# Cross attention in a decoder layer: probabilities transposed in full blocks across heads, values stationary on four column tiles

### Which function is being tuned?

```python
q = apply_rope(proj(query, Wq, bq, Lq), q_cos, q_sin)      # [B, 16, 256, 16]
k = apply_rope(proj(key, Wk, bk, Lk), k_cos, k_sin)        # [B, 16, 77, 16]
v = proj(value, Wv, bv, Lk)
scores = jnp.einsum('bhqd,bhkd->bhqk', q, k) * scale
attn = jax.nn.softmax(scores, axis=-1)
out = jnp.einsum('bhqk,bhkd->bhqd', attn, v)
out = out.transpose(0, 2, 1, 3).reshape(B, Lq, DIM)
return out @ Wo.T + bo
...
x = _layernorm(x + _L0_attn_ref(...))
x = _layernorm(x + _L0_xattn_ref(x, ctx_1024, ctx_1024, ...))
x = _layernorm(x + _L0_ffn_ref(...))
```

### Which lines change?

- Scores of a batch now come chunk by chunk: a unit is 8 heads and 128 rows, both row halves of the first 8 heads first. The 8 heads' 616 probabilities are padded to 640 columns and transposed as five full 128-column blocks, across the borders of heads; a group is four blocks, five groups to a batch, and all transposed probabilities of a batch stay in SBUF (`prT`).
- The values of a batch are laid out by 12 small DMAs (`place_values`) into a tile that matches the blocks (`vbd`). They are stationary, 32 columns for two heads on each of four column tiles; the probabilities are the moving operand, 256 columns. The result is transposed already.
- Denominators are 20 further matmuls against a constant 0/1 matrix. VectorE takes the reciprocal of 128 x 128, four matmuls against another constant spread it over each head's 16 rows, and VectorE multiplies. Separate transposes of the output and their copy are gone; ScalarE copies the numerators instead.
- The second half of the weighing, the denominators and the spreading stand at the beginning of the next step. Values of all batches are kept in a tile of the last stage that is free until then.

```diff
+def value_pieces():
+    pieces = []
+    for h in range(8):
+        at = h * LK
+        while at < (h + 1) * LK:
+            n = min((h + 1) * LK, (at // P + 1) * P) - at
+            pieces.append((h, at // P, at % P, at - h * LK, n))
+            at += n
+    return pieces
+PIECES = value_pieces()
...
-        vcur = sb("vcur", [LK, H, DV])
+        vbd = sb("vbd", [P, DC, 4, 2, 2, DK])
         smax = sb("smax", [P, 4, 8])
-        pr = sb("pr", [P, 4, 8 * LK])
-        prT = sb("prT", [LK, 2, 4, P])
-        denb = sb("denb", [P, TT, H])
-        ob = sb("ob", [P, TT, D])
-        obT = sb("obT", [P, TT, DC, P])
+        pr = sb("pr", [P, 4, KC * P])
+        prT = sb("prT", [P, DC, TT, KC, P])
+        rden = sb("rden", [P, P])
+        num_b = sb("num_b", [P, DC, T])
+        obT = sb("obT", [P, DC, T])
...
+            def place_values(b):
+                after(sp, av_mm, 1, b - 1, 1)
+                for h, i, row, key, n in PIECES:
+                    values = vx[key:key + n, b, :, h, :] if isinstance(b, int) else \
+                        vx[key:key + n, bass.ds(b, 1), :, h, :].rearrange("k b c e -> k (b c) e")
+                    sp.dma_start(vbd[row:row + n, :, h // 2, i - h // 2, h % 2, :], values).then_inc(vbd_in, 16)
...
-                t, c = u // 2, u % 2
+                c, t = u // 2, u % 2
...
-            def probs_T(b, u, s):
-                n = 2 * u + s
-                if s == 0:
-                    after(pe, s_exp, 4, b, u + 1)
-                if n == 0:
-                    after(pe, pt_out, 8, b - 1, 8)
+            def probs_T(b, g):
+                if g < 4:
+                    after(pe, s_exp, 4, b, g + 1)
+                if g == 0:
+                    after(pe, pt_out, GROUPS, b - 1, GROUPS)
                 else:
-                    after(pe, pt_out, 8, b, n)
+                    after(pe, pt_out, GROUPS, b, g)
                 for j in range(4):
-                    k = 4 * s + j
-                    last = nc.tensor.transpose(PT[0:LK, j * P:(j + 1) * P], pr[:, u, k * LK:(k + 1) * LK], ident)
+                    n = 4 * g + j
+                    last = nc.tensor.transpose(PT[:, j * P:(j + 1) * P], pr[:, n // KC, n % KC * P:(n % KC + 1) * P], ident)
                 last.then_inc(pt_mm, 1)
-            def weigh_values(b, u, s):
-                n = 2 * u + s
-                after(pe, pt_out, 8, b, n + 1)
-                if n == 0:
-                    after(pe, vcur_s, 1, b, 1)
-                    after(pe, qT_out, 1, b, 1)
-                if n == 4:
-                    after(pe, o_b, 2, b, 1)
-                for j in range(4):
-                    h = 8 * (u % 2) + 4 * s + j
-                    last = mm(PB[:, h * DV:(h + 1) * DV], prT[:, s, j, :], vcur[:, h, :])
-                last.then_inc(av_mm, 1)
+            def weigh_values(b, c):
+                after(pe, pt_out, GROUPS, b, (3, GROUPS)[c])
+                if c == 0:
+                    after(pe, vbd_in, 16 * len(PIECES), b, 16 * len(PIECES))
+                for d in range(2):
+                    for m in range(4):
+                        last = mm(PB[32 * m:32 * m + 32, c * T:(c + 1) * T],
+                                  vbd[:, c, m, d, :, :].rearrange("p s e -> p (s e)"), prT[:, c, :, m + d, :], d == 0, d == 1)
+                if c == 1:
+                    last.then_inc(av_mm, 1)
+            def denominators(b):
+                for i in range(KC):
+                    for c in range(DC):
+                        for t in range(TT):
+                            n = 32 * (c * TT + t)
+                            last = mm(PT[n:n + 32, 0:P], key_heads[:, i, :], prT[:, c, t, i, :], i == 0, i == KC - 1)
+                last.then_inc(den_mm, 1)
+            def spread_reciprocals(b):
+                after(pe, rden_s, 1, b, 1)
+                for c in range(DC):
+                    for t in range(TT):
+                        last = mm(PT[:, c * T + t * P:c * T + (t + 1) * P], sel[:, c * TT + t, :], rden[:])
+                last.then_inc(rden_mm, 1)
...
+                if Cc:
+                    weigh_values(c, 1)
+                    denominators(c)
                 if Bb:
                     numerators(b, 1)
                 if A:
                     if first:
                         pe.wait_ge(L["qkw"], 32)
                     kq_proj(a, 1, w["aq"], q_mm)
-                if Cc and not A:
-                    weigh_values(c, 3, 1)
                 if Bb:
                     after(pe, o_a, 2, b, 2)
                     transpose_rows(PA, oa).then_inc(oaT_mm, 1)
-                if Cc and A:
-                    weigh_values(c, 3, 1)
+                if Cc:
+                    spread_reciprocals(c)
                 values_in_step_1(3, 4)
                 if Bb:
                     after(pe, oaT_out, 1, b, 1)
@@ -519,9 +576,6 @@
                     if first:
                         pe.wait_ge(projbd_s, DC)
                     features(a, 0)
-                if Cc:
-                    after(pe, o_b, 2, c, 2)
-                    transpose_rows(PB, ob).then_inc(obT_mm, 1)
                 if A:
                     if first:
                         pe.wait_ge(L["cst"], 16)
@@ -534,13 +588,15 @@
                     D_.prep_tensor(pe, 0)
                     D_.prep_tensor(pe, 1)
                 if Cc:
-                    after(pe, obT_out, 1, c, 1)
-                    rows_times(PB, obT, w["xo"]).then_inc(wx_mm, 1)
+                    after(pe, o_b, 1, c, 1)
+                    for t in range(TT):
+                        last = project(PB[:, t * D:(t + 1) * D], lambda d: obT[:, d, t * P:(t + 1) * P], lambda d: w["xo"][:, d, :], DC)
+                    last.then_inc(wx_mm, 1)
                     if not Bb:
                         D_.prep_tensor(pe, 7)
                 if Bb:
                     after(pe, x1_s, TT, b, TT)
-                    after(pe, pt_out, 8, b - 1, 8)
+                    after(pe, o_b, 1, b - 1, 1)
                     if isinstance(b, int) and b == 0:
                         pe.wait_ge(pre_dve, 13)
                     transpose_rows(PT, x1).then_inc(x1T_mm, 1)
@@ -606,19 +662,15 @@
                 if A:
                     kv(a, 1)
                 if Bb:
-                    probs_T(b, 0, 0)
                     scores(b, 1)
                 if A and not first:
                     kv(a, 2)
                 if Bb:
-                    probs_T(b, 0, 1)
+                    probs_T(b, 0)
                 if A:
                     features(a, 3)
                 if first:
                     kv(a, 2)
-                if Bb:
-                    weigh_values(b, 0, 0)
                 if Cc:
                     after(pe, z_s, 1, c, 1)
                     after(pe, h_act, 2, c, 2)
@@ -629,43 +681,35 @@
                     pre_values(0)
                     pre_bias()
                 if Bb:
-                    weigh_values(b, 0, 1)
-                    probs_T(b, 1, 0)
                     scores(b, 2)
+                    probs_T(b, 1)
                 if Bb and not A:
                     D_.prep_tensor(pe, 5)
                 if A:
                     kv(a, 3)
                 if Bb:
-                    probs_T(b, 1, 1)
-                    weigh_values(b, 1, 0)
+                    scores(b, 3)
+                    probs_T(b, 2)
                 if A:
                     features_T(a, 0)
                 if Bb:
-                    weigh_values(b, 1, 1)
-                    probs_T(b, 2, 0)
-                if Bb:
-                    scores(b, 3)
-                    probs_T(b, 2, 1)
-                    weigh_values(b, 2, 0)
+                    weigh_values(b, 0)
                 values_in_step_1(7)
                 if Cc:
                     after(pe, stz_s, TT, c, TT)
                     mm(PC[:, 0:D], z[:, 0:P], w3c_s[:])
+                if Bb:
+                    probs_T(b, 3)
                 if A:
                     numerators(a, 0)
                 if Cc:
                     mm(PC[:, D:2 * D], z[:, P:2 * P], w3c_s[:]).then_inc(c_mm, 1)
-                if Bb:
-                    weigh_values(b, 2, 1)
-                    probs_T(b, 3, 0)
                 if Bb and not A:
                     D_.prep_tensor(pe, 6)
                 if A:
                     features_T(a, 1)
                 if Bb:
-                    probs_T(b, 3, 1)
-                    weigh_values(b, 3, 0)
+                    probs_T(b, 4)
...
-                nc.scalar.activation(pr[:, u, :], pr[:, u, :], ACT.Exp, scale=SCALE).then_inc(s_exp, 1)
-            def pt(b, n):
-                s = n % 2
-                after(act, pt_mm, 8, b, n + 1)
-                if n >= 2:
-                    after(act, av_mm, 8, b, n - 1)
-                else:
-                    after(act, av_mm, 8, b - 1, 7 + n)
-                cp(prT[:, s].rearrange("k j t -> k (j t)"), PT[0:LK, :]).then_inc(pt_out, 1)
```

(103 more changed lines are left out.)

### Where does the old version spend its time?

The page is one execution under the profiler, slowest core; times in us unless marked ns, Lnnn a source line. Parts: engine busy times, 40 slices in busy tenths (PEclk is TensorE's granted clock), DMA queues, the critical chain, the costliest instruction groups (busy, mean ns, idle before and its releaser), DMA issues.

```text
span 555.7 us, 8334 instructions
## 1 busy us (share of the span) xinstructions
PE 497.3 (89%) x2778; PEld 382.2 (69%) x2778; DVE 347.1 (62%) x729; ACT 185.4 (33%) x275; POOL 110.4 (20%) x176
## 2 busy tenths in 40 slices
PE   5798989989998999899899989998998796599990
PEld 4566758966985798689668966985786564355660
DVE  1865476278657856874876278658865642356784
ACT  2122235424434442453344325434431331122210
POOL 2213100030023010301400130023033211412325
PEclk9887999999998999999999699999997988599996
DMA  8800010001001000100010001000000001211200
GB/s 300 270 1 1 1 38 1 2 0 58 1 21 57 2 0 19 57 0 19 16 41 0 19 0 57 0 19 19 0 1 19 21 1 39 57 38 38 57 1 19
DMA packets 13545, 18.17 MB, mean 33 GB/s; under 512 B 2570, under 2 KB 9235, under 8 KB 13396
## 3 DMA queue, kind: packets, MB, share of 16 engines
q1 hardware_dynamic: 12562, 16.02, 8.7%
q0 software_dynamic: 384, 0.79, 0.5%
q10 hardware_dynamic: 578, 1.09, 0.5%
HBM read 13.43 MB, written 4.72 MB: 33 GB/s over the span
## 4 chain that ended last, share of the span: by engine, by line
PE 64%; issue 10%; DVE 9%; POOL 3%; DMA 1%; ACT 1%; DVEq 0%; POOLq 0%; ACTq 0%
PE psum_b L310 12%; PE psum_a L310 10%; PE psum_features L310 9%; PE psum_c L310 6%; PE psum_probs_t L467 6%; PE psum_scores L310 4%; PE psum_features L1446 4%; PE psum_features L418 2%; PE psum_scores L1446 2%; DVE x L901 2%; PE psum_a L1472 1%; POOL rs L1077 1%; PE psum_b L1472 1%; PE psum_b L592 1%; PE psum_c L434 1%
## 5 line engine op out<-in xcount | busy, mean ns | idle before, releaser
L310 PE MATMUL psum_features<-projbd,qk 128*128 128x512 f32 x128 | 63.0, 616 | 6.0 <-DVE phi L845 4.4
L310 PEld LDWEIGHTS psum_b<-vcur,prT 77*128 77x128 f32 x512 | 64.9, 196 | 3.8 <-issue 3.3
L310 PE MATMUL psum_b<-vcur,prT 77*128 77x17 f32 x512 | 63.3, 257 | 0.0
L677 ACT ACTIVATE prT<-psum_probs_t 77x512 f32<-77x512 f32 x64 | 37.9, 592 | 69.2 <-PE psum_probs_t L467 68.6
L901 DVE TENSOR_SCALAR x<-y,mv,rs 128x256 f32<-128x256 f32 x48 | 37.6, 824 | 21.0 <-POOL rs L1077 20.9
L832 DVE TENSOR_REDUCE fmax<-psum_features 128x16 f32<-128x1024 f32 x32 | 39.0, 1219 | 15.2 <-PE psum_features L310 14.9
L467 PE MATMUL psum_probs_t<-cst,pr 128*77 128x128 f32 x256 | 42.6, 290 | 0.6 <-ACT pr L703 0.6
L696 ACT ACTIVATE phi<-phi 128x1024 f32<-128x1024 f32 x32 | 33.6, 1049 | 23.2 <-DVE phi L845 23.2
L310 PEld LDWEIGHTS psum_features<-projbd,qk 128*128 128x128 f32 x128 | 23.4, 197 | 25.9 <-issue 17.5
L310 PE MATMUL psum_features<-xT,weights 128*128 128x256 f32 x128 | 35.9, 431 | 4.8 <-DMA xT<-in_xT 4.8
L845 DVE TENSOR_TENSOR phi<-psum_features,shift 128x1024 f32<-128x1024 f32 x32 | 39.2, 1224 | 1.1
(11 more groups left out here) (208 smaller groups left out, 867.3 us busy)
## 6 DMA issues: line engine op xcount, KB each, us to landing
w<-in_w_units SPq DMA_DIRECT2D x9, 256.0 KB, 2.7
xT<-in_xT SPq DMA_DIRECT2D x8, 256.0 KB, 2.8
xrow<-in_x SPq DMA_DIRECT2D x8, 256.0 KB, 3.0
x_rows<-x SPq DMA_DIRECT2D x8, 256.0 KB, 2.2
out<-x SPq DMA_DIRECT2D x8, 256.0 KB, 2.1
w_units<-in_w_units SPq DMA_DIRECT2D x1, 1152.0 KB
cst<-in_cst ACTq DMA_DIRECT2D x1, 845.0 KB, 7.3
ctxT<-in_ctxT SPq DMA_DIRECT2D x1, 616.0 KB, 9.9
```

The costliest lines, as they stand in the source:

```text
L310: return nc.tensor.matmul(o, l, r, start=start, stop=stop)
L677: return nc.scalar.activation(o, i, ACT.Copy, scale=s)
```

### How long did it take before?

| | |
|---|---|
| time, median of 3 runs | 555.75 us (554.93 to 556.77) |
| span of the profiled execution | 555.7 us |
| TensorE matmul (PE) busy | 497.3 us (89%) |
| TensorE weight load (PEld) busy, overlaps PE | 382.2 us (69%) |
| VectorE (DVE) busy | 347.1 us (62%) |
| ScalarE (ACT) busy | 185.4 us (33%) |
| GpSimd (POOL) busy | 110.4 us (20%) |
| chain that ended last | PE 64%, issue 10%, DVE 9%, POOL 3% |
| DMA packets | 13545, 18.17 MB; 2570 of them under 512 B |

### Faster or slower?

Change in run time: +7.6%.

The changed kernel takes 602.88 us (median; 596.47 to 605.99) against 555.7 us before: a ratio of 1.0756, 95% interval 1.07 to 1.0812. The execution profiled has a span of 594.7 us.

A forecast was written before the change was run, and what follows sets the result against it. The prediction took TensorE to bound the step; about 25 us more from six full steps and zero to 4 us from the last batch, with some overlap perhaps better than assumed, led to 579 us, range 560 to 596 us.

The forecast's parts named there:

- scores 3: Late half of a step: the last scores, now directly after the value product, wait about 2.5 us for the third subtraction.
- the weighing: Late half of a step: it waits about 1.7 us behind the feature copy of 1.02 us and another copy.
- The wait of the next transposes: Late half of a step: TensorE's next transposes wait about 0.7 us for the exponential and a copy.
- the price of column tiles: TensorE's new matmuls: one pass in four hidden; eight 256-column matmuls cost nine passes, 2.1 us; denominators 2.3 us.
- the early half of a step: TensorE, back to back there, gains half the weighing, denominators and spreading, loses a value group and output transposes: +4.1 us.
- The late half: TensorE work in the second part of a step falls by 5.0 us, but waits give 4.9 us back.
- six full steps give about 25 us: All full steps together: the kernel gets about 25 us longer, mostly from +4.1 us in each early half.
- the longer chain of the last batch: End of the kernel: with nothing to hide the last batch's longer chain, zero to 4 us are added.
- The way to be faster that I named: Each step: four column tiles at once, little waiting of scores 3, about 2 us saved; 543 us; faster given 0.11.

### Why was the prediction right in direction and short in size?

The main cause: the change is slower through its order, not its arithmetic. The value products used to stand between the links of the score chain (scores, maximum, subtraction, exponential, transpose, copy, over three engines). Without them TensorE's matmuls wait 5.5 us in the late half of each step, where that chain runs (2.79 + 0.14 + 1.76 + 0.76), and after such waits its granted clock falls to half: sixteen passes that take 1.97 us elsewhere take 3.47 us there. The work was then put in another order, with none added or removed: TensorE's first feature transposes before the last scores, its first numerators of self-attention before the weighing, and VectorE's third maximum and subtraction before the feed-forward statistics. This brought the kernel from 604.5 us down to 545.3 us. The second cause is one queue: twelve small copies that stood behind a store held up the last part by 12.0 us, and the store put behind them alone gave 12.9 us back.

- Foreseen and right: scores 3, the last of a batch's four, would wait for the third subtraction on VectorE (2.5 us forecast, 2.79 us measured), and the weighing behind the feature copy and another copy (1.7 and 1.76). The wait of the next transposes, forecast at 0.7 us, was the weight load's (0.93 us), under which the matmuls stood still for only 0.14 us. One wait was not foreseen: 0.76 us before the next step's first projection, where a value group used to cover a copy.
- Wrong, the price of column tiles (matmuls with 32 stationary columns, each on its own quarter of TensorE's columns): I took from the scores' two row halves that one pass in four is hidden, hence 2.1 us for a weighing half and 2.3 us for the denominators. They take 0.89 and 1.21 us. Sixteen plain passes of 0.23 us would take 3.7 us, so the four tiles run side by side, a factor of 4.1. The Trainium skill, "TensorEngine Tiling (Array Packing)", section "Theoretical Speedup", gives up to 4 times for a dimension of at most 32, and the trace agrees with it.
- So the early half of a step, forecast at +4.1 us, is +1.8 us with the measured durations (0.89 + 1.21 + 0.95, less 0.80 and 0.44 us for what is gone). The late half loses 7.1 us of value and transpose groups, gets about 1.0 us of weighing and 5.5 us of waits: -0.6 us. By this sum a step should be 1.2 us longer at full clock. With the waits filled by idle transposes and the clock at 1.00 it was 1.6 us longer (51.8 against 50.2 us).
- The step that failed: "six full steps give about 25 us" counted waits and work at one clock, the 1.00 of the stretch it was read from. The first six of the seven stretches of a step's length did grow by 22.4 us (329.8 against 307.4 us in the two profiles), but for a reason not in the sum: the granted clock, 0.86 to 0.97 in these stretches after the change, where four of the six had 1.00 before. With the waits filled, the six took 309.7 us. The too dear tiles made up for the missing clock, and the forecast of the steps came near in this execution by chance.
- The other step that failed: the longer chain of the last batch, put at "zero to 4 us". The end, from the last step on, grew by 14.5 us; with the store put behind the copies it was 3.2 us shorter than before the change. I had not followed the SyncE queue, where the twelve copies stand behind a store that waits for the second layer norm, nor the tile shared with the last stage, which ScalarE may not write before they land. These two misses put the time, 602.88 us, past the 596 us at the upper end of the range. In the profiled execution, with 596.47 us the shortest of the four, the end alone goes beyond the forecast; in a profile of the same kernel at 605.24 us the six stretches grew by 30.3 us and the end by 11.1 us, so there the lower clock adds its part.
- The way to be faster that I named, all four tiles at once and little waiting of scores 3, had the right price for the tiles (1.0 us a half, 1.2 us for the denominators); the little waiting did not hold. With the step's order mended it did: scores 3 wait at most 0.5 us, a step takes 48.4 us against 50.2 us before, and with the step's and the queue's order both mended the changed kernel is 3.6% faster than the kernel before (ratio 0.9636, 0.9465 to 0.9808).

Open: which of TensorE's two moved groups gives how much was not tried apart. Whether the kernel before, which had one step at a clock of 0.88 itself, would gain from the same moves was not tried. Why the clock falls in some steps and not in others of one execution is not shown.

### What carries over to other kernels?

Work that is removed from an engine in program order may have been the cover of another engine's chain: before it is counted as a gain, walk the new order and put what remains between the links. A wait on TensorE costs more than its length where the clock falls after it, so count the waits at both clocks. Follow small copies through their queue to whatever stands in front of them, and to the last user of the tile they write or read.

### What was not expected of the hardware?

- After 4.7 us of waits in one half of a step (2.79, 0.14 and 1.76), the numerators' sixteen passes took 3.47 us, at the lower level of TensorE's clock (1.2 GHz), instead of 1.97 us at the upper (2.4 GHz); thirty-two idle transposes a step in those waits made the whole kernel 33 us faster than without them.
- The Trainium skill, "TensorE: Matmul & The Clock Gate", section "Loop structure matters more than you think", says that matmuls kept back to back stay at the high clock and that a long DMA wait between them loses it. The trace agrees in direction, with waits that were for VectorE and ScalarE and lasted at most 2.8 us: the granted clock is 0.88 with the waits and 1.00 with them filled, in four steps of each.
- Twelve copies of 64-byte runs, 79 KB in all, occupied the SyncE queue for 10.5 us, about 0.87 us each, where a 256 KB store occupied it for 0.38 us.
- A reciprocal of 128 x 128 on VectorE took 0.95 us, one of 128 x 16 took 0.25 us.
